# Two tiles in every 16 groups fetched by one-row transfers from two issuing engines, with loads for four groups

## What was changed

Two tiles in each block of 16 groups, the last tile of each octet of 8 groups, are now fetched row by row into two buffers, 25 tiles in a loop instead of 13 (the first octet of a loop still takes all its tiles from GpSimd). While one octet runs, the rows for the next one are issued: SyncE 56 (7 in each group), ScalarE 72 (9 in each group), each loading the source numbers of two groups at once, in every second group. ScalarE issues them behind its tanh (first loop) or its scaled copies (second loop) instead of ahead of them, and none in the last octet of a loop. Indices and edge attributes are loaded for four groups at once, two such quads ahead; the mask stays at one group per load.

```diff
-BY_SP, BY_ACT = 6, 4
-SP_ROWS = P - BY_ACT * (BLOCK - 3)
+OCTET = 8
+SP_ROWS = 56
+ACT_ROWS = P - SP_ROWS
...
+def has_direct(slot, turn):
+
+
+    return slot % OCTET == OCTET - 1 and not (isinstance(turn, int) and turn == 0 and slot < OCTET)
 
 
 def landed(slot, turn):
 
 
-    return turn * landed_per_block(slot % RING) + 64 * (slot // RING + 1) - (16 if slot == BLOCK - 1 else 0)
-
-
-def landed_per_block(ring):
-    return 64 * (BLOCK // RING) - (16 if ring == RING - 1 else 0)
+    ring = slot % RING
+    first = 16 if ring == RING - 1 and not (isinstance(turn, int) and turn == 0) else 0
+    here = sum(48 if has_direct(s, turn) else 64 for s in range(ring, slot + 1, RING))
+    return turn * (64 * (BLOCK // RING) - (32 if ring == RING - 1 else 0)) + first + here
+
+
+def direct_landed(slot, turn, rows):
+
+
+    return (turn + (1 if slot == BLOCK - 1 else 0)) * (16 * rows)
...
-        direct_rows = sb("direct_rows", [P, ROW1])
-        direct_src = sb("direct_src", [1, NB * P], I32)
-        indices = sb("indices", [P, RING, GROUP], I32)
+        direct_rows = sb("direct_rows", [P, 2, ROW1])
+        direct_src = sb("direct_src", [1, 2, P], I32)
+        indices = sb("indices", [P, BLOCK, GROUP], I32)
...
-        def direct_nodes(engine, turn, first, count):
+        def direct_nodes(engine, half, first, count):
 
             return nc.values_load_multi_w_load_instructions(
-                direct_src[0:1, bass.ds(turn * P + first, count)], engines=[engine], min_val=0, max_val=N - 1,
+                direct_src[0:1, half, first:first + count], engines=[engine], min_val=0, max_val=N - 1,
                 skip_runtime_bounds_check_because="sources are node numbers")[1]
 
-        def sp_share(slot):
-            first = BY_SP * (slot - 3)
-            return first, min(BY_SP, SP_ROWS - first)
+        def next_half(slot):
+
+            return (slot // OCTET + 1) % 2
+
+        def next_loads(slot, turn):
+
+
+            return (turn + 1) * 16
...
+            def quad_of(step, ahead):
                 at, slot, turn = step.item()
-                ring = slot % RING
-                if slot >= RING:
-                    wait(sp, gathered[ring], landed(slot - RING, turn))
-                else:
-                    wait(sp, gathered[ring], turn * landed_per_block(ring))
-                sp.dma_start(indices[:, ring, :], src_lanes[:, bass.ds(at * GROUP, GROUP)])\
-                  .then_inc(index_loaded[ring], 16)
-                wait(sp, edge_product, at - RING + 1)
-                sp.dma_start(stream[:, ring, 0:P], edge_attr_t[:, bass.ds(at * P, P)])\
-                  .then_inc(attr_loaded[ring], 16)
-
-            def direct0(step):
-                at, slot, turn = step.item()
-                if slot >= 3:
-                    first, count = sp_share(slot)
-                    nodes = direct_nodes(mybir.EngineType.SP, turn, first, count)
-                    wait(sp, rows_added, at - slot)
-                    for i in range(count):
-                        sp.dma_start(direct_rows[first + i:first + i + 1, 0:ROW0], table0[bass.ds(nodes[i], 1), :])\
-                          .then_inc(sp_rows0, 16)
-            for at in range(RING):
-                load0(Step(0, at, BLOCK, NG))
+                q = slot // 4 + ahead
+                return q % QUADS, turn + q // QUADS, at + 4 * ahead
+
+            def load_indices(ring, at, loaded):
+                sp.dma_start(indices[:, 4 * ring:4 * ring + 4, :].rearrange("p a b -> p (a b)"),
+                             src_lanes[:, bass.ds(at * GROUP, 4 * GROUP)]).then_inc(loaded[ring], 16)
+
+            def load_attributes(ring, at):
+                sp.dma_start(stream[:, ring, :], edge_attr_t[:, bass.ds(at * P, 4 * P)]).then_inc(attr_loaded[ring], 16)
+
+            def load_sources(half, octet, loaded):
+                sp.dma_start(direct_src[0:1, half, :], src_direct[bass.ds(octet, 1), :]).then_inc(loaded[half], 16)
+
+            for q in range(2):
+                load_indices(q, 4 * q, index_loaded)
+                load_attributes(q, 4 * q)
+            load_sources(1, 1, direct_loaded)
...
+            def load0(step):
+                at, slot, turn = step.item()
+                last = isinstance(turn, int) and turn == NB - 1
+                if slot % 4 == 0:
+                    if not (last and slot >= BLOCK - 8):
+                        wait(sp, rows_added, at - 4)
+                        ring, _, later = quad_of(step, 2)
+                        load_indices(ring, later, index_loaded)
+                        load_attributes(ring, later)
+                if slot % OCTET == 0:
+                    wait(sp, rows_added, at)
+                    hold(sp, sp_passed)
+                    wait(sp, msg_gelu, at - 1)
+                    hold(sp, sp_passed)
+                    if not last:
+                        load_sources(slot // OCTET, turn * 2 + slot // OCTET + 2, direct_loaded)
+                if last and slot >= OCTET:
+                    return
+                half = next_half(slot)
+                count = SP_ROWS // OCTET
+                if slot % OCTET == 0:
+                    wait(sp, direct_loaded[half], (turn + 1) * 16)
+                    hold(sp, sp_passed)
+                if slot % 2 == 0:
+                    nodes[:] = direct_nodes(mybir.EngineType.SP, half, slot % OCTET * count, 2 * count)
+                for i in range(count):
+                    to = slot % OCTET * count + i
+                    sp.dma_start(direct_rows[to:to + 1, half, 0:ROW0],
+                                 table0[bass.ds(nodes[slot % 2 * count + i], 1), :]).then_inc(sp_rows0[half], 16)
+            walk_blocks(sp, 0, load0)
...
+            def load1(step):
+                at, slot, turn = step.item()
+                last = isinstance(turn, int) and turn == NB - 1
+                if slot % 4 == 0:
+                    if not (last and slot >= BLOCK - 8):
+                        wait(sp, rows_summed, at - 4)
+                        ring, _, later = quad_of(step, 2)
+                        load_indices(ring, later, index1_loaded)
+                if slot % OCTET == 0:
+                    wait(sp, rows_summed, at)
+                    hold(sp, sp_passed)
+                    wait(sp, ends_done, at - 1)
+                    hold(sp, sp_passed)
+                    if not last:
+                        load_sources(slot // OCTET, turn * 2 + slot // OCTET + 2, direct1_loaded)
+                if not (isinstance(at, int) and at < RING):
+                    load_mask(step)
...
             def gather0(step):
                 at, slot, turn = step.item()
                 ring = slot % RING
-                wait(pool, index_loaded[ring], (rounds(slot, turn) + 1) * 16)
+                wait(pool, index_loaded[slot // 4], (turn + 1) * 16)
                 wait(pool, rows_added, at - RING + 1)
                 hold(pool, pool_passed)
-                for j in range(GROUP - 1 if slot == BLOCK - 1 else GROUP):
+                for j in range(GROUP - 1 if has_direct(slot, turn) else GROUP):
                     nc.gpsimd.indirect_dma_start(
                         rows[:, ring, j * ROW0:(j + 1) * ROW0], None, table0[:, :],
-                        bass.IndirectOffsetOnAxis(ap=indices[:, ring, j:j + 1], axis=0)).then_inc(gathered[ring], 16)
+                        bass.IndirectOffsetOnAxis(ap=indices[:, slot, j:j + 1], axis=0)).then_inc(gathered[ring], 16)
...
+            def direct0(step):
+                at, slot, turn = step.item()
+                if isinstance(turn, int) and turn == NB - 1 and slot >= OCTET:
+                    return
+                half, count = next_half(slot), ACT_ROWS // OCTET
+                if slot % OCTET == 0:
+                    wait(act, rows_added, at)
+                    wait(act, direct_loaded[half], (turn + 1) * 16)
+                    hold(act, act_passed)
+                if slot % 2 == 0:
+                    nodes[:] = direct_nodes(mybir.EngineType.Activation, half, SP_ROWS + slot % OCTET * count, 2 * count)
+                for i in range(count):
+                    to = SP_ROWS + slot % OCTET * count + i
+                    act.dma_start(direct_rows[to:to + 1, half, 0:ROW0],
+                                  table0[bass.ds(nodes[slot % 2 * count + i], 1), :]).then_inc(act_rows0[half], 16)
+
             def edges0(step):
-                if (c := step.item(0)) and c[1] >= 3:
-                    at, slot, turn = c
-                    first = SP_ROWS + BY_ACT * (slot - 3)
-                    nodes = direct_nodes(mybir.EngineType.Activation, turn, first, BY_ACT)
-                    wait(act, rows_added, at - slot)
-                    for i in range(BY_ACT):
-                        act.dma_start(direct_rows[first + i:first + i + 1, 0:ROW0], table0[bass.ds(nodes[i], 1), :])\
-                          .then_inc(act_rows0, 16)
                 if (c := step.item(1)):
```

(182 more changed lines are left out.)

2 lines of the change are left out of this document (removed).

## The computation

```python
# layer 0, per edge
edge_input = jnp.concatenate([x[src], edge_attr], axis=-1)
messages = _gelu(edge_input @ mW1 + mb1) @ mW2 + mb2
gates = jax.nn.sigmoid(_gelu(edge_input @ gW1 + gb1) @ gW2 + gb2)
aggregated = jax.ops.segment_sum(messages * gates, dst, num_segments=x.shape[0])
...
# layer 1, per edge
agg_sum = jax.ops.segment_sum(x[src], dst, num_segments=n)
hp = jax.nn.relu(x @ W_pool + b_pool)
agg_max = jax.ops.segment_max(hp[src], dst, num_segments=n)
```

## The kernel as it stood

| what | value |
|---|---|
| time, median of 3 runs | 2277.95 us (2277.24 to 2279.02) |
| profiled execution, its own time | 2276.8 us |
| its span | 2274.9 us |
| TensorE, VectorE, GpSimd busy | 1627.8, 1629.9, 1628.6 us |
| ScalarE busy | 571.5 us |
| first loop, 44 to 1068 us: TensorE, VectorE, ScalarE, GpSimd busy | 777.67, 676.31, 242.82, 774.34 us |
| second loop, 1168 to 2193 us: TensorE, VectorE, ScalarE, GpSimd busy | 689.97, 799.99, 221.26, 774.65 us |
| granted clock of TensorE in the two loops | 0.99 and 0.91 |

### Its profile

How to read it: one execution, slowest core, us unless ns; L and a number is a source line. 1 busy time by engine, 2 the same in 40 slices (tenths; PEclk the granted TensorE clock), 3 DMA queues, 4 the chain that set the end, 5 groups by cost and what they waited for, 6 DMA issues and landing times. The chain is left out here.

```text
span 2274.9 us, 55769 instructions
## 1 busy us (share of the span) xinstructions
PE 1627.8 (72%) x8977; PEld 1211.1 (53%) x8977; DVE 1629.9 (72%) x7013; ACT 571.5 (25%) x1706; POOL 1628.6 (72%) x1754
## 2 busy tenths in 40 slices
PE   6787777777777777777876666666666667766675
PEld 4555444444544444454546565566565556666542
DVE  6666666666666666666767877777787777778777
ACT  5222222222222222222642222222222222222213
POOL 4777777777777777775657777777777777777742
PEclk8999999999999999999878999989999998899997
DMA  6333333333333333333134444444444444444431
GB/s 202 96 93 96 94 94 93 95 94 94 94 94 94 94 94 95 94 94 92 43 95 123 121 122 121 119 124 123 120 123 120 123 124 119 124 120 121 122 93 63
DMA packets 220119, 242.27 MB, mean 106 GB/s; under 512 B 100136, under 2 KB 171452, under 8 KB 219901
## 3 DMA queue, kind: packets, MB, share of 16 engines
q0 software_dynamic: 78624, 161.55, 27.9%
q1 hardware_dynamic: 138136, 77.61, 12.6%
q10 hardware_dynamic: 3141, 1.20, 0.2%
HBM read 226.86 MB, written 13.26 MB: 106 GB/s over the span
## 5 line engine op out<-in xcount | busy, mean ns | idle before, releaser
L630 POOL DMA_INDIRECT rows<-table,indices x819 | 774.6, 946 | 262.2 <-issue 231.6
L581 POOL DMA_INDIRECT rows<-table,indices x819 | 774.7, 946 | 259.4 <-issue 253.3
L887 PE MATMUL ps<-rows,ident 128*128 128x384 f32 x780 | 304.6, 513 | 218.9 <-DMA rows<-table,indices 218.7
L772 ACT ACTIVATE ends<-ps,is_end 128x96 f32<-128x96 f32 x832 | 216.2, 342 | 804.2 <-PE ps L979 774.9
L1143 DVE TENSOR_SCALAR onehot<-ps,dst_rel,gate 128x128 f32<-128x128 f32 x832 | 338.5, 407 | 87.0 <-DVE gate L1133 81.9
L1249 DVE TENSOR_TENSOR_SCAN scanned<-stream,ps 96x512 f32<-96x512 f32 x208 | 252.7, 1215 | 140.5 <-PE ps L971 140.1
L1228 DVE TENSOR_SCALAR onehot<-ps,dst_rel 128x128 f32<-128x128 f32 x832 | 285.5, 344 | 85.3 <-PE ps L987 81.4
L971 PE MATMUL ps<-ident,rows 128*96 128x128 f32 x819 | 144.5, 303 | 270.4 <-DMA rows<-table,indices 246.6
L859 PE MATMUL ps<-w_edge,stream 128*128 128x384 f32 x832 | 307.4, 493 | 0.0
L887 PEld LDWEIGHTS ps<-rows,ident 128*128 128x128 f32 x780 | 132.9, 190 | 310.4 <-DMA rows<-table,indices 257.0
L960 PE MATMUL ps<-onehot,ends 128*96 128x128 f32 x1664 | 243.7, 293 | 42.3 <-ACT ends L772 41.5
(11 more groups left out here) (123 smaller groups left out, 1384.6 us busy)
## 6 DMA issues: line engine op xcount, KB each, us to landing
stream<-same_dst SPq DMA_DIRECT2D x208, 192.0 KB
rows<-table,indices POOLq DMA_INDIRECT x1638
direct_rows<-table SPq DMA_DIRECT2D x988, 0.8 KB
direct_rows<-table SPq DMA_DIRECT2D x988, 0.8 KB
stream<-in_edge_attr_t SPq DMA_DIRECT2D x208, 64.0 KB
direct_rows<-table ACTq DMA_DIRECT2D x676, 0.8 KB
direct_rows<-table ACTq DMA_DIRECT2D x676, 0.8 KB
indices<-in_src_lanes SPq DMA_DIRECT2D x416, 2.0 KB
```

The lines of the kernel that those rows point to most:

```text
L581: nc.gpsimd.indirect_dma_start(rows[:, ring, j * ROW0:(j + 1) * ROW0], None, table0[:, :], bass.IndirectOffsetOnAxis(ap=indices[:, ring, j ...
L630: nc.gpsimd.indirect_dma_start(rows[:, ring, j * ROW1:(j + 1) * ROW1], None, table1[:, :], bass.IndirectOffsetOnAxis(ap=indices[:, ring, j ...
L887: last = nc.tensor.matmul(ps[:, 2 * (slot % 2) + j, 0:2 * ROW0], ident[:, :], rows[:, ring, 2 * j * ROW0:2 * (j + 1) * ROW0], start=False, ...
```

## On the chip

The edit cost 23.6% of the run time.

| | before | after |
|---|---|---|
| time, median (4 runs each, one chip) | 2278.45 us (2277.24 to 2279.02) | 2817.48 us (2801.80 to 2831.81) |
| ratio, 95% interval | | 1.236 (1.232 to 1.240) |
| span of the profiled execution | 2274.9 us | 2800.0 us |
| first loop, GpSimd's first to last gather | 1023.1 us | 1345.9 us |
| second loop, the same | 1023.0 us | 1214.2 us |

The change made the kernel 539 us slower. In the profiled executions the two loops account for +322.8 and +191.2 us of the 525.1 us between the spans.

What follows compares the result with a forecast made beforehand. The prediction took ScalarE's in-order stream to bound both loops, at 6.15 and 5.7 us per group against GpSimd's 4.84. Adding 246 and 156 us to 2278 gave 2680 us, range 2470 to 2840.

Steps and rivals of the forecast that it cites:

- GpSimd sets the pace, and 12 tiles less are worth 30 us: Both edge loops: one gather every 1.25 us; 12 fewer tiles save 15 us per loop if nothing else becomes slower.
- ScalarE becomes the slowest at 6.15 and 5.7 us per group: First and second loop: ScalarE's in-order stream exceeds GpSimd's 4.84 us per group, adding 246 and 156 us.
- the sum: Second loop, ScalarE per group: copies 1.04 us, then transfers 3.6 and loads 1.1, 5.7 us in all.
- A load of 18 numbers takes 2.2 us: ScalarE's register load for two groups, scaled from 0.484 us for four numbers: 2.2 us, 1.1 per group.
- 3.6 was put down: ScalarE's nine row transfers per group: about 3.6 us, at about 0.40 us per row.
- gelu-to-tanh wait: First loop, ScalarE: the tanh begins 1.35 us after the first gelu began, counted in each group.
- The 0.1 us for issue: First loop, ScalarE: an estimated 0.1 us of issue per group in the 6.15 us.
- the wait for the logits is no longer hidden: First loop: with the tanh ahead of the transfers, ScalarE's wait for VectorE's logits is exposed, 1.35 us per group.
- SyncE's share fits: SyncE's stream: its 7 rows per group and its loads should fit.

## Looking back

### Why the kernel became slower, and where the prediction missed

The main cause is ScalarE's in-order stream. The change gave it nine one-row transfers in each group and a load of 18 source numbers in every second, on top of its activations. That makes 6.53 us per group in the first loop (mean of four groups read), where GpSimd needs 4.84; GpSimd then waits for the ring. With ScalarE cut to four transfers per group (six of the rows as one run) and eight numbers per load, and the rest of the change left alone, the kernel took 2271.2 us instead of 2817.5. With nine transfers and the registers loaded once per loop it took 2270.6, but there the transfers themselves also became 0.5 to 0.8 us shorter per group. Either relief is enough, because the slowdown is what transfers and loads add up to above 4.84 us. Both kernels leave out some of the right rows, so they show the cause and are no faster versions; no run that fetched the right rows came below the time before. ScalarE's busy time stayed at 570 us of the span, since neither loads nor issues count as busy.

*GpSimd sets the pace, and 12 tiles less are worth 30 us.* This held, as far as runs without the right rows can show it. With ScalarE at four transfers per group and SyncE's loads at multiples of 16 bytes, the loops took 1010 us each instead of 1023 and the kernel 2251.1 us, 32 us below the 2283.5 of before measured beside it (25.8 us between the profiled spans).

*ScalarE becomes the slowest at 6.15 and 5.7 us per group, the kernel at 2680 us.* The engine and the direction were right, the size was short: 6.53 us and, in the second loop, 5.90 us (1132.1 us from the first direct tile's products to the last's, over 24 octets of 8 groups, the last octet without ScalarE's transfers), so +539 instead of +402 us. In the second loop that is not all ScalarE's work: after its transfers its copies still waited up to about 1 us for TensorE in some groups, which the sum had left out. The measured 2817.5 us lies near the top of the predicted 2470 to 2840.

*A load of 18 numbers takes 2.2 us, in proportion to 0.484 us for 4.* This is the mis-sized term. The loads took 1.64 and 4.05 us in turn, 2.85 on average, which over 100 loads in each loop is 130 us more in both than was put down; 137 us (539 less 402) were missing. Proportion failed both ways: the short loads stayed below 2.2 us, the long ones came to nearly twice that. The row for four numbers held only loads that began at multiples of 16 bytes, as ScalarE's did before the change; the step from there to 18 numbers per load broke that. With every load at a multiple of 16 bytes all of ScalarE's took 1.64 us, and the kernel 2547.4 us. SyncE's own loads of six numbers, in the trace of before, already took 0.89 and 1.44 us in turn, and would have warned.

Of the other terms, nine transfers took 3.17 to 3.69 us where 3.6 was put down, and the gelu-to-tanh wait 1.34 to 1.48 us where 1.35 was. The 0.1 us for issue rested on no row; the gaps between the pieces came to about 0.3 us per group (6.53 less 1.41, 1.42 for loads and 3.39 for transfers).

*With the tanh ahead of the transfers, the wait for the logits is no longer hidden and adds 1.35 us per group.* The wait is there, but the old order would not have been better. With the transfers put back ahead of the tanh the kernel took 2925.4 us, 108 us more: VectorE's gate waited 628.0 us for the tanh instead of 89.0, and TensorE 510.6 us for VectorE instead of 213.2, behind transfers that they could have run beside. At nine transfers per group the change's order is the better one.

*SyncE's share fits.* This missed by a little. With ScalarE cut to four transfers the second loop still took 1031 us, and only after SyncE's loads of 14 numbers were cut from 1.36 and 3.1 us in turn to about 1.36 it took 1010. In the changed kernel itself that is hidden behind ScalarE: issuing the masks ahead of SyncE's boundary waits took away the scan's 109 us of waiting for masks, and the time stayed at 2819.5 us.

The Trainium skill has two figures beside this. "Runtime: NRT & Kernel Launch", section "Instruction fetch mechanics", puts such a load from HBM at about 200 ns per register. Loads from the on-chip buffer at a multiple of 8 bytes come near it (4.05 us / 18 = 225 ns); at a multiple of 16 they do not (1.64 / 18 = 91 ns). "DMA: Bandwidth & Descriptors", section "Latency and other measured facts", gives a floor of about 600 ns for one load; the measured 0.484 us for four numbers lies below it, and the measurement decides.

### What to carry to other kernels

Add up each engine's whole stream for one iteration, with its register loads, its issues and its exposed waits, and hold it against the pace of the slowest engine; the busy share shows none of these. An engine that was 25% busy had about 2.3 us of room in a group of 5, and five more transfers with their loads took more. Where source numbers or offsets are loaded into registers, start each load at a multiple of 16 bytes; here eight numbers took 0.72 us and six 0.89, so a count in fours may pay as well (six ran on SyncE and eight on ScalarE, and no run varied the count alone). When an engine must issue many transfers, try the small operation that others wait for ahead of them; at nine transfers per group that was worth 108 us.

### What the runs showed of the hardware

- A load of numbers into registers depends on its first address. From a multiple of 16 bytes: 4 numbers 0.484 us, 6 about 0.89, 8 about 0.72, 14 about 1.36, 18 about 1.64. From a multiple of 8 bytes alone: 6 about 1.44, 14 about 3.1, 18 about 4.05. The loads of 4, 8 and 18 are ScalarE's, those of 6 and 14 SyncE's.
- Nine one-row transfers took 3.2 to 3.7 us of ScalarE's stream, and 2.65 to 2.84 in the groups read where their register values stayed the same through the loop.
- TensorE's granted clock has two levels here, 1.2 and 2.4 GHz; as a mean, in shares of the higher, it was 0.84 and 0.81 in the two loops of the changed kernel, where TensorE waited for ScalarE, and 0.99 and 0.91 before. With ScalarE cut to four transfers it was 0.99 in the first loop and still 0.86 in the second. No run here separates what that cost.
